# A selective scan: three of four states read out by token instead of every second one

## The edit

Three of four states are read out by token (before, one of two), so a batch has twelve turned and scaled states and four multiplied on VectorE. In each batch the token states 4 and 5, 8 and 9, 12 and 13 are first added to each other by GpSimd (`pair_sum`), and TensorE adds the pair as one. The ring of scaled states grows from three to six, that of the multiplied ones shrinks from four to two, and the sum over the states lags the scan by six states instead of four. Gate, projection and statistics of a batch, and GpSimd's `rstd_of`, come two steps later.

```diff
-        R, RD, RT, LAG = 4, 3, 3, 4
+        R, RD, RC, RT, LAG = 4, 3, 2, 6, 6
...
-        by_token = lambda n: n % 2 == 0
+        by_token = lambda n: n % 4 != 3
+        tokens = lambda n: n // 4 * 3 + min(n % 4 + 1, 3)
+        channels = lambda n: (n + 1) // 4
+        opens_pair = lambda n: n % 4 == 0 and n % NS != 0
+        closes_pair = lambda n: n % 4 == 1 and n % NS != 1
+        pairs = lambda n: sum(closes_pair(m) for m in range(n + 1))
+        adds = lambda n: sum(not opens_pair(m) for m in range(n + 1))
...
-                for n in range(LAST):
-                    inject(n)
-                    if n >= NS and n % NS == 12:
+                def pair_sum(n):
+                    pool.wait_ge(s.scaled.sem, s.scaled.at(0, tokens(n)))
+                    one, two = (hcT[:, (tokens(m) - 1) % RT, :, :] for m in (n - 1, n))
+                    pool.tensor_tensor(two, one, two, ALU.add).then_inc(s.summed.sem, 1)
+
+                for n in range(LAST + 6):
+                    if n < LAST:
+                        inject(n)
+                    if n >= 6 and closes_pair(n - 6):
+                        pair_sum(n - 6)
+                    if n >= NS and n < LAST and n % NS == 14:
                         rstd_of(n // NS - 1)
...
                 def turn(n):
-                    j = n // 2
+                    j = tokens(n) - 1
                     pe.wait_ge(s.state.sem, s.state.at(0, n + 1))
                     if j >= 1:
                         pe.wait_ge(s.scaled.sem, s.scaled.at(0, j))
...
                 def add(n):
-                    i, k, j = n // NS, n % NS, n // 2
+                    i, k = n // NS, n % NS
+                    if opens_pair(n):
+                        return
                     if by_token(n):
-                        pe.wait_ge(s.scaled.sem, s.scaled.at(0, j + 1))
+                        j = tokens(n) - 1
+                        if closes_pair(n):
+                            pe.wait_ge(s.summed.sem, s.summed.at(0, pairs(n)))
+                        else:
+                            pe.wait_ge(s.scaled.sem, s.scaled.at(0, j + 1))
...
-                    if 1 <= i < B and k == 7:
+                    if 1 <= i < B and k == 9:
                         project(i - 1)
...
                     if j >= RT:
-                        act.wait_ge(s.added.sem, s.added.at(0, 2 * (j - RT) + 1))
+                        m = (j - RT) // 3 * 4 + (j - RT) % 3
+                        if opens_pair(m):
+                            act.wait_ge(s.summed.sem, s.summed.at(0, pairs(m + 1)))
+                        else:
+                            act.wait_ge(s.added.sem, s.added.at(0, adds(m)))
...
-                    if 1 <= i < B and k == 5:
+                    if 1 <= i < B and k == 7:
                         gate(i - 1)
...
-                    if 1 <= i < B and k == 9:
+                    if 1 <= i < B and k == 11:
                         stats(i - 1)
```

More of the change, by code:

```diff
@@ L1292, in stage_scan @@
         c_cols = sb("c_cols", [P, NT, NS])
-        delta, dx, skip_w, y2 = sb("delta", [P, 2, T]), sb("delta_x", [P, 2, T]), sb("skip_w", [P, 2, P]), sb("y2", [P, 2, L])
+        delta, dx, skip_w = sb("delta", [P, 2, T]), sb("delta_x", [P, 2, T]), sb("skip_w", [P, 2, P])
         dB, h = (sb(k, [P, R, 2, L]) for k in ("inject", "state"))
-        hc, hcT = net.xw[:, 0:R * 2 * L].rearrange("p (r c t) -> p r c t", r=R, c=2), sb("by_token", [P, RT, TPB, 2 * P])
+        hc, hcT = net.xw[:, 0:RC * 2 * L].rearrange("p (r c t) -> p r c t", r=RC, c=2), sb("by_token", [P, RT, TPB, 2 * P])
+        y2 = net.xw[:, RC * 2 * L:(RC + 1) * 2 * L].rearrange("p (c t) -> p c t", c=2)
         a_neg, a_exp = sb("a_neg", [P, 2, NS]), sb("a_exp", [P, 2, NS])
@@ L1302, in stage_scan @@
                        f"delta:{B} dx:{B} cc_ps:2 c_cols:2 inject:{LAST} decay:{LAST} state:{LAST} "
-                       f"c_ps:{LAST // 2} readout:{LAST // 2} turned:{LAST // 2} scaled:{LAST // 2} added:{LAST} "
+                       f"c_ps:{LAST // 4} readout:{LAST // 4} turned:{LAST * 3 // 4} scaled:{LAST * 3 // 4} summed:{LAST} added:{LAST} "
                        f"y2:{B} y_ps:{B} stats:{B} agg:{B} var_eps:{B} rstd:{B} xn:{B} xn_ps:{B} x_out:{B}")
@@ L1408, in c_row @@
                 def c_row(n):
-                    k, j = n % NS, n // 2
+                    k, j = n % NS, channels(n) - 1
                     if j >= 1:
@@ L1427, in add @@
                     else:
+                        j = channels(n) - 1
                         pe.wait_ge(s.readout.sem, s.readout.at(0, j + 1))
-                        last = pe.matmul(sum_bank(i)[:, :], ident, flat(hc[:, j % R, :, :]), start=False, stop=(k == NS - 1))
+                        last = pe.matmul(sum_bank(i)[:, :], ident, flat(hc[:, j % RC, :, :]), start=False, stop=(k == NS - 1))
                     last.then_inc(s.added.sem, 1)
@@ L1519, in scale @@
                 def scale(n):
-                    i, k, j = n // NS, n % NS, n // 2
+                    i, k, j = n // NS, n % NS, tokens(n) - 1
                     act.wait_ge(s.turned.sem, s.turned.at(0, j + 1))
@@ L1604, in scan @@
                     if n >= R and by_token(n - R):
-                        dve.wait_ge(s.turned.sem, s.turned.at(0, (n - R) // 2 + 1))
+                        dve.wait_ge(s.turned.sem, s.turned.at(0, tokens(n - R)))
+                    elif n >= R:
+                        dve.wait_ge(s.readout.sem, s.readout.at(0, channels(n - R)))
                     dve.tensor_tensor_scan(flat(h[:, n % R, :, :]), flat(dA[n % RD]), flat(dB[:, n % R, :, :]), 0.0, ALU.mult, ALU.add).then_inc(s.state.sem, 1)
                 def read(n):
-                    j = n // 2
+                    j = channels(n) - 1
                     dve.wait_ge(s.state.sem, s.state.at(0, n + 1))
                     dve.wait_ge(s.c_ps.sem, s.c_ps.at(0, j + 1))
-                    if j >= R:
-                        dve.wait_ge(s.added.sem, s.added.at(0, 2 * (j - R) + 2))
-                    dve.tensor_tensor(hc[:, j % R, :, :], h[:, n % R, :, :], both(c_bank[:, 0:L]), ALU.mult).then_inc(s.readout.sem, 1)
+                    if j >= RC:
+                        dve.wait_ge(s.added.sem, s.added.at(0, adds(n - 4 * RC)))
+                    dve.tensor_tensor(hc[:, j % RC, :, :], h[:, n % R, :, :], both(c_bank[:, 0:L]), ALU.mult).then_inc(s.readout.sem, 1)
                 def gate(i):
-                    dve.wait_ge(s.added.sem, s.added.at(0, NS * (i + 1)))
+                    dve.wait_ge(s.added.sem, s.added.at(0, adds(NS * (i + 1) - 1)))
                     if i >= 1:
```

## The computation

```python
delta = softplus(x_ssm[..., :1] * w_dt + b_dt)      # one step size for each token and channel
B, C = x_ssm[..., 1:17], x_ssm[..., 17:]            # 16 values for each token
A = -exp(A_log)
for t in range(256):                                # for each batch, channel d and state n
    h[d, n] = exp(delta[t, d] * A[d, n]) * h[d, n] + delta[t, d] * B[t, n] * xc[t, d]
    y[t, d] = sum over n of h[d, n] * C[t, n]       # the read-out
y = (y + xc * D_param) * silu(z)
out = layernorm(x + y @ W_out)
```

## The kernel as it stood

| | |
|---|---|
| time, median of 3 runs | 1940.89 us (1936.13 to 1943.41) |
| the profiled execution, its time | 1940.75 us |
| its span | 1938.9 us |
| busy over the whole span | PE 82%, VectorE 52%, ScalarE 45%, GpSimd 32% |
| the 128 scans, first to last start | 588.6 to 817.2 us |
| busy in 740 to 760 us | PE 20.00, VectorE 19.93, ScalarE 14.66, GpSimd 14.87 us |

### One profiled run, no edit

How to read it: one execution, slowest core, us unless ns; L and a number is a source line. 1 busy time by engine, 2 the same in 40 slices (tenths; PEclk the granted TensorE clock), 3 DMA queues, 4 the chain that set the end, 5 groups by cost and what they waited for, 6 DMA issues and landing times. The chain is left out here.

```text
span 1938.9 us, 31796 instructions
## 1 busy us (share of the span) xinstructions
PE 1580.4 (82%) x11363; PEld 1166.8 (60%) x11363; DVE 1016.6 (52%) x2431; ACT 871.4 (45%) x1935; POOL 629.1 (32%) x701
## 2 busy tenths in 40 slices
PE   4699986999869999958299988999844993879986
PEld 3366663666645666648177777777743772646654
DVE  6566455663657899830356534556341221545543
ACT  5455444554566777614244444444420320335550
POOL 3587316872305687620300010000116006011111
PEclk7799988999877999968599999999866997879995
DMA  8200000000007455151330000000002003000000
GB/s 234 74 12 17 12 1 8 13 16 13 1 6 90 66 80 77 34 124 35 107 111 1 1 1 1 1 0 1 1 1 68 4 25 47 2 1 2 2 2 22
DMA packets 71056, 63.65 MB, mean 33 GB/s; under 512 B 25112, under 2 KB 57288, under 8 KB 70920
## 3 DMA queue, kind: packets, MB, share of 16 engines
q1 hardware_dynamic: 67128, 55.56, 13.6%
q0 software_dynamic: 3072, 6.30, 1.6%
q10 hardware_dynamic: 720, 0.02, 0.0%
HBM read 48.03 MB, written 9.57 MB: 30 GB/s over the span
## 5 line engine op out<-in xcount | busy, mean ns | idle before, releaser
L1348 POOL TENSOR_TENSOR inject<-delta_x,b_rows 128x512 f32<-128x512 f32 x128 | 159.8, 1272 | 81.6 <-DVE delta_x L1585 42.2
L1606 DVE TENSOR_TENSOR_SCAN state<-bank,inject 128x512 f32<-128x512 f32 x128 | 150.7, 1210 | 4.9 <-ACT bank L1516 4.7
L2030 POOL TENSOR_TENSOR ve<-mv,eps 128x1 f32<-128x1 f32 x32 | 6.1, 192 | 352.1 <-DVE mv L2167 352.1
L1516 ACT ACTIVATE bank<-delta,a_neg 128x255 f32<-128x255 f32 x256 | 109.4, 472 | 15.9 <-DVE state L1606 14.9
L3046 DVE TENSOR_REDUCE top<-bank 128x2 f32<-128x512 f32 (+1 forms) x96 | 61.9, 687 | 71.6 <-PE bank L2788 50.9
L2108 ACT ACTIVATE U<-bank 128x512 f32<-128x512 f32 x128 | 73.0, 592 | 47.4 <-PE bank L2053 47.4
L2581 DVE TENSOR_TENSOR shared_hid<-shared_gate,bank 128x256 f32<-128x256 f32 x64 | 26.4, 420 | 125.5 <-ACT shared_gate L2501 74.3
L2128 ACT ACTIVATE Z<-bank 128x512 f32<-128x512 f32 x64 | 34.7, 594 | 123.3 <-PE bank L2085 123.3
L2442 PE MATMUL bank<-xT,sg 128*128 128x256 f32 x128 | 46.3, 444 | 53.7 <-DVE shared_hid L2581 48.9
L591 POOL TENSOR_TENSOR rotated<-rot_cos,rot_sin 128x512 f32<-128x512 f32 x56 | 70.9, 1270 | 50.9 <-DVE rot_sin L897 50.9
L597 POOL TENSOR_TENSOR inv_norm<-sum_sq,neghalf 128x16 f32<-128x16 f32 x28 | 82.1, 2931 | 4.2 <-POOL sum_sq L595 0.5
(11 more groups left out here) (550 smaller groups left out, 4303.4 us busy)
## 6 DMA issues: line engine op xcount, KB each, us to landing
b_rows<-b_rows_dram SPq DMA_DIRECT2D x32, 512.0 KB, 8.7
v<-v SPq DMA_DIRECT2D x32, 130.0 KB, 2.3
slots<-zero SPq DMA_DIRECT2D x10, 256.0 KB, 3.5
moe_w<-in_L_ffn_rg_dram SPq DMA_DIRECT2D x1, 2048.0 KB, 8.7
moe_w<-in_L_ffn_ru_dram SPq DMA_DIRECT2D x1, 2048.0 KB, 14.3
wqkv<-in_L_ffn_wqkv_dram SPq DMA_DIRECT2D x2, 768.0 KB
slots_out<-y SPq DMA_DIRECT2D x1, 1280.0 KB, 7.9
x_tok<-in_L_attn_x_dram SPq DMA_DIRECT2D x4, 256.0 KB, 4.8
```

What stands on the lines that cost most here:

```text
L1348: pool.tensor_tensor(dB[:, n % R, :, :], dx[:, :, seq(n)], both(b_all[:, q % 4, n % CH, :]), ALU.mult).then_inc(s.inject.sem, 1)
L1516: last = act.activation(dA[n % RD][:, c, 1:L], delta[:, c, i * L + 1:(i + 1) * L], ACT.Exp, scale=a_neg[:, c, k:k + 1])
L1606: dve.tensor_tensor_scan(flat(h[:, n % R, :, :]), flat(dA[n % RD]), flat(dB[:, n % R, :, :]), 0.0, ALU.mult, ALU.add).then_inc(s.state.sem, 1)
```

## A guess before measuring

VectorE was taken to bound the scan at 26.1 us a batch. Saving 2.7 us less 0.5 us in seven batches (7 x 2.2 = 15 us), less about 1 us for lag, gave 1927 us, range 1916 to 1941.

## Measured

Run time stayed within half a per cent, up by 0.5%.

The changed kernel takes 1951.1 us (median of 10 runs, 1946.19 to 1952.8), the kernel before beside it 1941.38 us: a ratio of 1.005, 95% interval 1.0038 to 1.0061. It is slower, by some 10 us or 0.5%. The profiled execution has a span of 1951.8 us (before: 1938.9 us).

A forecast was written before the change was run, and what follows sets the result against it.

The forecast's parts named there:

- VectorE alone would need 26.1 us a batch: Scan, VectorE: 28.8 us a batch of 16 states less 2.7 us for four reads; eight batches would save 21 us.
- stays the longest, by about a microsecond: Scan: VectorE at 26.1 us a batch still exceeds ScalarE at 25.1 us and GpSimd at some 25 us.
- the 25.1 us reckoned for ScalarE: Scan batch, ScalarE: 16 decays, at most 15.1 us, and twelve scalings at 0.84 us, 10.0 us.
- the 25 us for GpSimd: Scan batch, GpSimd: 16 injections, 20.4 us, three pair sums, 3.8 us, plus the norm's roots.
- The saving: Scan batch, VectorE: four of eight reads go, at 0.666 us each, 2.7 us of its own time.
- The rings cover most of the unevenness ... 0.5 us a batch back: Scan: rings of four states and three decays cover most unevenness between engines; 0.5 us a batch of the saving is lost.
- The pair sums: Scan batch, GpSimd: three sums, each estimated at an injection's length (1.272 us), 3.8 us together.
- Nothing gained in the first batch: First scan batch: no saving, since step sizes are still made there; seven batches gain 2.2 us each, 15 us.
- The other side: Turn, scaling, next turn share one bank: about 1.9 us a state, scan 15 us longer, 1956 us; slower given 0.10.

The follow-up runs named there:

- a run with 0.82: The changed kernel with the C row ahead of the turn on TensorE and no pair sums on GpSimd: 1941.0 us, ratio 1.0007 to the kernel before.

## Looking back

### Why the prediction was wrong

The prediction was 1927 us, a gain of 14 us; the kernel lost 10 us. What work moves where was right, and what that work does to the engines' waits was wrong.

**The main cause.** VectorE does 15.7 us less work in the scan stage and waits 27.1 us more; the difference is the 11.4 us by which the stage got longer. It waits above all for what TensorE and ScalarE make for it: the step sizes in the first batch, and the C row (the row of C spread over the partitions) for each state that it still multiplies. In the programs of these two engines both now stand behind more turns, which fill one bank, and more scalings, which empty it. 6.9 us fall in the first batch: with that batch alone read out as before, it took 36.3 us instead of 42.6 us. The rest is lost at 0.3 to 0.8 us a batch, and 1.2 us in the last. With the C row issued ahead of the turn and the pair sums left out, a steady batch fell from 27.3 to 26.2 us, below the 26.7 us of before. No run gave the turns a second bank, so how much the single bank costs, apart from the order of the two programs, is argued from the trace and not shown.

**"VectorE alone would need 26.1 us a batch" and "stays the longest, by about a microsecond".** This step failed first. The 26.1 us are 28.8 us less 2.7 us, and 28.8 us is the mean of eight batches, of which the first two took 35.7 and 34.5 us; a steady batch took 26.7 us. From there the same sum gives 24.0 us, less than the 25.1 us reckoned for ScalarE and the 25 us for GpSimd: there was no margin to begin with. Measured in a steady batch were 24.77 us for VectorE, 24.84 us for GpSimd and 22.70 us for ScalarE. The saving, too, was sized too high: VectorE's busy time in a steady batch fell by 1.84 us, not by 2.7 us. A read's 0.666 us overlaps its neighbour, since in sequence the next scan starts 0.58 us after the read, so four reads are 2.3 us; and where VectorE now waits, other such overlaps are lost.

**"The rings cover most of the unevenness ... 0.5 us a batch back".** This step failed too, and with it the gain. Three engines at 83 to 91% of 27.27 us wait for each other: VectorE waits 2.5 us in each steady batch, where it had hardly waited, and that is more than it saved. 0.94 and 0.73 us of it are at two reads whose C row stands in TensorE's program behind the third of three turns. No ring of states or decays helps there. Before the first of these reads each turn had to wait until the scaling before it emptied the bank, and the turns came 1.62 and 1.79 us apart; before the second, TensorE was at other products.

**The pair sums.** They were priced as busy time of GpSimd, and that price was right (1.276 us for an estimate of 1.27 us). What they also take away is GpSimd's gaps, and VectorE needs them for the step sizes of the next batch, two sums or products with both operands in SBUF. In the change as it stands this hardly shows: the two took 2.33 us in a steady batch, before the change 2.22 us. With the C row moved ahead of the turn the waits for it vanished, and the steady batch stayed at 27.3 us but for one (25.75 us), because an instruction of 0.69 us took up to 4.2 us. Without the pair sums alone it also stayed at 27.3 us, with TensorE busy in 26.25 us of it. With both edits it took 26.15 us, and the kernel was level with the one before (ratio 1.0007, 0.9997 to 1.0016). Two limits lay close behind each other, and taking away one showed only the other.

**"Nothing gained in the first batch".** It lost 6.9 us, the largest single part. There VectorE must wait for step sizes that come by TensorE and ScalarE, and both now do more turns and scalings in between: its waits for them rose from 6.3 to 13.5 us, and were 6.7 us with the old pattern in that batch. Issuing the products for them earlier on TensorE made it worse (45.5 us), and putting ScalarE's share in them ahead of its scaling gave back 2 us in this batch (40.6 us). TensorE's granted clock over the batch fell from 0.88 to 0.74, but that is not the reason: a run with 0.82 took 42.3 us, one with 0.83 and the old pattern 36.3 us. How the rest divides between the order of the two programs and the one bank stays open.

**The other side was named, and its number came near partly by chance.** The prediction's strongest counter-case was a chain of turn, scaling and next turn through the one bank, at about 1.9 us a state for the whole stage, 15 us in all. Measured were 1.6 to 1.8 us between turns where the chain held, and 11.4 us. But a steady batch took 1.70 us a state, before the change 1.67 us, and 6.9 of the 11.4 us came in the first batch by the waits for step sizes, of which the counter-case said nothing.

### What to carry to other kernels

Take the length of a steady batch, not the mean of a stage with long first batches, when engines are compared: here 26.7 and 28.8 us, and the margin of one microsecond was in the difference. When work leaves a full engine for engines at 75%, look at what the full engine needs from them and what stands ahead of it in their programs, round trips through a single buffer included: in this kernel a turn cannot start before the bank is emptied, so fill and empty times add, and so does whatever the emptying engine has ahead. Treat an engine's gaps as a resource if another engine needs them: a filled gap can show up as a longer instruction elsewhere, counted as busy. When removing a shown wait changes nothing, remove it together with the next suspect before giving it up; here each of two edits alone left the steady batch at 27.3 us and both together took off 1.1 us.

### What the runs showed of the hardware

A VectorE product or sum of two operands in SBUF took 0.69 us undisturbed. With the C row ahead it took 4.21 us in one batch: GpSimd ran an injection, a pair sum and one more injection beside it without a gap, and it ended 0.55 us after the last of them. Work of GpSimd without a gap does not always hold it that long: one batch earlier it took 1.74 us, ended 0.55 us after the injection beside which it began, and GpSimd's pair sum after that took 1.72 us instead of 1.28 us. What decides who waits is not shown. VectorE's scans and reads, with one operand in PSUM, kept their 1.2 and 0.67 us beside the same injections. In the other direction it is milder: in the changed kernel GpSimd's injections in 700 to 800 us took 1.313 us in the mean, 1.272 us before. Four of the 59 took 1.73 us, each of them beside a held product of VectorE (1.64 us); none of the others took over 1.31 us.

The Trainium skill, page "SBUF — State Buffer", section "Who interferes with whom", states that a VectorE instruction with two SBUF inputs contends with a GpSimd instruction that reads SBUF, and that one with at most one SBUF input, outside the two-port modes, does not. The trace agrees on both (4.21 against 0.69 us; the scan at 1.2 us throughout). The Trainium skill, same page, section "SBUF: two separate sides", says that whichever starts first gets the pair of ports for the whole instruction and the other blocks; here, in the batch with 4.21 us, VectorE's instruction was also passed over by two GpSimd instructions that began after it.
